# Two layers of windowed attention and gated MLP run as one six-stage pipeline instead of four phases

### Which function is being tuned?

```python
x = x + _layernorm(_L0_attn_ref(_layernorm(x), ...))       # token attention
x = x + _layernorm(_L0_ffn_ref(_layernorm(x), ...))        # the change is here
x = x + _layernorm(_L1_attn_ref(_layernorm(x), ...))       # latent attention
x = x + _layernorm(_L1_ffn_ref(_layernorm(x), ...))        # mixture of experts

def _layer(x, wqkv, qs, ksc, wo, lg, lb, w1, b1, w2, b2):  # _L0_ffn_ref calls it for l in 0, 1
    h = shift_token(x)               # upper half of the features from the token before
    q, k, v = to_heads(split(h @ wqkv))                    # 8 heads of 64
    q, k = rotary_xpos(l2norm(q) * qs, l2norm(k) * ksc)
    x = x + merge(local_attention(q, k, v)) @ wo           # window 64, softmax
    h = layer_norm(shift_token(x)) * lg + lb
    a, g = split(h @ w1 + b1)                              # 341 columns each
    return x + (a * gelu(g)) @ w2 + b2
```

### Which lines change?

The eight pairs of layer and sequence become items of one stream. Between the two layers one place of the stream is left empty. Each step now has six stages: `ahead`, `front`, `back`, `done`, the gated MLP of one sequence (`gone`), and in layer 1 the closing normalisation (`past`). TensorE makes the shifted input of every item. The gated products are 256 tokens wide instead of 512. The latent weights are split in the one step numbered `between`.

```diff
-        steps = [tuple(at(s - stage) for stage in range(4)) for s in range(n_seq + 3)]   # per layer
+        items = [Item(k, n_seq) for k in range(LAYERS * n_seq)]
+        at_position = {item.number: item for item in items}            # number = k + layer: one hole
+        steps = [tuple(at_position.get(s - stage) for stage in range(6)) for s in range(LAYERS * n_seq + 5)]
+        between, closing = hole + 1, len(steps) - 1
-    a_order, b_order, c_order = ["KT", "S0", "P0", "Y0"], ["QT", "Y1", "S1"], ["K", "P1", "Q"]
-    short_order = ["yT0", "V0", "V1", "yT1", "zT", "out"]
+    a_order, b_order, c_order = ["KT", "S0", "P0", "Y0"], ["QT", "Y1", "mA", "S1"], ["K", "P1", "mG", "Q"]
+    short_order = ["mS", "yT0", "V0", "mX", "V1", "zT", "yT1", "mO", "out"]
```

TensorE's order in a step, with the lines that are new marked:

```diff
                     if front:
                         projected("K", front)
+                    if gone:
+                        shift_up(gone)
                     if back:
                         transposed("KT", back, ...)
+                    if gone:
+                        short.wait_drained(pe, "mS", gone)
                     if done:
                         y_transposed(0, done)
                     if front:
                         values_projected(0, front)
                     if back:
                         transposed("QT", back, ...)
                     if done:
                         probs_transposed(1, done)
+                    if gone:
+                        turn_shifted(gone)
                     if back:
                         masked(0, back)
                         scores(0, back)
                     if done:
                         attended(1, done)
+                    if gone:
+                        hidden_products("mG", gone)
                     if front:
                         values_projected(1, front)
+                    if gone:
+                        hidden_products("mA", gone)
                     if front:
                         projected("Q", front)
+                    if ahead:
+                        turn_input(ahead)
                     if done:
                         y_transposed(1, done)
                     if back:
                         masked(1, back)
                         scores(1, back)
-                    if ahead:
-                        turn_input(ahead)
+                    if gone:
+                        gated_output(ahead, done, gone)
                     if back:
                         probs_transposed(0, back)
                     if done:
                         output(done, range(TILES))
                     if back:
                         attended(0, back)
```

VectorE's and ScalarE's orders, likewise:

```diff
 VectorE
                     if back:
                         add_sin("Q", back)
+                    if gone:
+                        take_shifted(gone)                  # copy, bn_stats, bn_aggr
+                    if past and past.layer:
+                        gated.moments(dve, "y", past, gated.ended(past, z))
                     if front:
                         keys_measured(front)
+                    if gone:
+                        scale_shifted(gone)
...
+                    if s == between:
+                        tables(1)
+                    if past and past.layer:
+                        gated.scaled(dve, "y", past, gated.ended(past, z))
+                    if gone:
+                        low_shifted(gone)
                     if back:
                         maxima(0, back)
                     if done:
                         normalised(1, done)
...
+                    if gone:
+                        multiply_gates(gone)
                     if back:
                         maxima(1, back)
...
+                    if gone:
+                        add_gated(gone)
 ScalarE
+                    if s == between:
+                        next_weights.set_high(act, range(3))
...
                     if front:
                         values_taken(0, front)
+                    if gone:
+                        take_shifted(gone)
                     if back:
                         exps(0, back)
+                    if gone:
+                        gelus(gone)
                     if front:
                         values_taken(1, front)
+                    if s == between:
+                        next_weights.set_high(act, range(3, 6))
-                    if done:
-                        y_taken(1, done)
                     if front:
                         squared_("Q", front)
                     if ahead:
                         halve_input(ahead)
+                    if done:
+                        y_taken(1, done)
                     if front:
                         raw_taken("Q", front)
                     if back:
                         exps(1, back)
```

More of the change, by code:

```diff
@@ new lines, in open_dve, with __init__, before, below @@
+        self.scaled(dve, self.starting)
+class Item(Seq):
+    def __init__(self, k, n_seq):
+        self.k, self.n_seq = k, n_seq
+        self.layer, self.index = k // n_seq, k % n_seq
+        self.number, self.parity, self.of = k + self.layer, k % 2, LAYERS * n_seq + 1
+        self.first, self.second, self.last = k == 0, k == 1, k == LAYERS * n_seq - 1
+    def before(self):
+        return Item(self.k - 1, self.n_seq)
+    def below(self):
+        return Item(self.k - self.n_seq, self.n_seq)
+    def tiles(self, whole):
+        return whole[:, self.index * TILES:(self.index + 1) * TILES, :]
+    def tile(self, whole, t):
+        return whole[:, self.index * TILES + t, :]
@@ L395, with __init__ @@
 class GatedEntry:
-    def __init__(self, nc, ctx, c, x, n_pairs, layer, same=None):
+    def __init__(self, nc, ctx, c, x, n_seq):
         def sb(name, shape):
[L400 to L436, removed]
+            return ctx.enter_context(nc.sbuf_tensor("m_" + name, shape, F32))
+        def sem(name):
+            return ctx.enter_context(nc.semaphore("m_" + name))
@@ L437, in moments, with residual @@
+    def residual(self, pool, item):
+        pool.wait_ge(self.scaled_["y"], self.place("y", item))
+        self.nc.gpsimd.tensor_tensor(item.tiles(self.x), item.tiles(self.x), self.out["y"][:, :, :], ALU.add)\
+            .then_inc(self.updated, 1)
+    def moments(self, dve, which, item, tiles):
+        nc, n = self.nc, self.place(which, item)
+        for t in range(TILES):
             ins = nc.vector.bn_stats(self.groups[which][:, t], tiles[t])
-        ins.then_inc(measured.sem, 1)
-        wait_apart(nc, dve, self.c, measured.sem, measured.done(which + "stats", seq), 1 if which else 0)
@@ L447, in scaled @@
+    def scaled(self, dve, which, item, tiles):
+        n = self.place(which, item)
+        dve.wait_ge(self.rooted[which], n)
+        for t in range(TILES):
             ins = self.nc.vector.tensor_scalar(self.out[which][:, t], tiles[t], self.mv[which][:, t, 0:1],
                                                self.rstd[which][:, t:t + 1], ALU.subtract, ALU.mult)
-        ins.then_inc(self.vec.sem, 1)
-    def shifted(self, seq):
-        return [self.shift.h[seq.parity][:, t] for t in range(QUAD)]
@@ L454, in measure_shifted, with shifted @@
[L454 to L464, removed]
+        ins.then_inc(self.scaled_[which], 1)
+    def shifted(self):
+        return [self.h[:, t] for t in range(TILES)]
@@ L466, in close_pool, with ended, wait_updated @@
+    def ended(self, item, z):
+        return [(self.z_last if item.last else item.tiles(z))[:, t] for t in range(TILES)]
+    def wait_updated(self, eng, item):
+        eng.wait_ge(self.updated, self.place("y", item))
     def close_pool(self, pool):
@@ L2027, in ffn_layers @@
[L2027 to L2029 removed]
+        table, masks, hT, hT_halves = room.table, room.masks, room.hT, room.hT_halves
+        raw, squares, swapped, turned, length = room.raw, room.squares, room.swapped, room.turned, room.length
+        tiny, inv, v, v_mid, top, bias = room.tiny, room.inv, room.v, room.v_mid, room.top, room.bias
@@ new lines, in low_half @@
+                def low_half(ahead):
+                    pool.wait_ge(h_high, ahead.k + 1)
+                    hT_halves.set_low((slice(None), slice(None)), hT[:, :]).then_inc(h_low, 1)
+                for u in range(2):
+                    nc.gpsimd.memset(v[u][:, :, :, HD:ONES], 1.0).then_inc(setup, 1)
+                nc.gpsimd.memset(hT[:, 0:1], 0.0).then_inc(setup, 1)
+                nc.gpsimd.memset(tiny[:, :], 1e-24).then_inc(setup, 1)
+                for s, (ahead, front, back, done, gone, past) in enumerate(steps):
+                    if ahead and ahead.second:
+                        leaving_stage.close_pool(pool)
+                    if ahead and ahead.layer == 0 and not ahead.first:
+                        entry.rsqrt(pool, ahead)
+                    if gone:
+                        gated.rsqrt(pool, "", gone)
+                    if past and past.layer:
+                        gated.rsqrt(pool, "y", past)
```

(116 more changed lines are left out.)

1235 lines of the change are left out of this document (451 added, 784 removed).

### What does the profiler show before the change?

How to read it: one execution, slowest core, us unless ns; L and a number is a source line. 1 busy time by engine, 2 the same in 40 slices (tenths; PEclk the granted TensorE clock), 3 DMA queues, 4 the chain that set the end, 5 groups by cost and what they waited for, 6 DMA issues and landing times. The chain is left out here.

```text
span 569.2 us, 12063 instructions; the slowest of 8 cores (561.0 to 569.2 us)
## 1 busy us (share of the span) xinstructions
PE 487.1 (86%) x4589; PEld 403.0 (71%) x4619; DVE 374.1 (66%) x904; ACT 365.6 (64%) x875; POOL 267.1 (47%) x284
## 2 busy tenths in 40 slices
PE   7888888865679987796799879699999999999995
PEld 3566666654458876675588767588788887889995
DVE  3486768866867765639787754627566567747764
ACT  3698988863468866355868754278867857543341
POOL 4127583145966941339777611245375534421210
PEclk8798989997879998977989999989999999999998
DMA  5600000005111010000000100040000000000000
GB/s 128 189 21 2 2 2 1 3 1 161 29 29 29 2 37 3 1 1 19 20 2 20 34 6 1 16 133 2 2 1 1 2 1 3 2 2 1 11 10 18
DMA packets 14330, 13.49 MB, mean 24 GB/s; under 512 B 4034, under 2 KB 11970, under 8 KB 14146
## 3 DMA queue, kind: packets, MB, share of 16 engines
q1 hardware_dynamic: 14274, 12.72, 8.4%
HBM read 9.02 MB, written 0.52 MB: 17 GB/s over the span
## 5 line engine op out<-in xcount | busy, mean ns | idle before, releaser
L2303 ACT ACTIVATE l_probs<-l_act,l_neg_max 128x256 f32<-128x256 f32 (+1 forms) x128 | 52.1, 428 | 30.1 <-DVE l_neg_max L2232 28.2
L2205 POOL TENSOR_TENSOR l_probs<-l_probs,l_sums 128x512 f32<-128x512 f32 x48 | 49.1, 1042 | 24.8 <-DVE l_sums L2256 24.7
L770 DVE SCALAR_TENSOR_TENSOR t_probs<-t_tanh_qk,token_pack_sb,t_dve 128x512 f32<-128x512 f32 x48 | 33.5, 739 | 28.1 <-ACT t_tanh_qk L894 28.1
L2232 DVE TENSOR_REDUCE l_neg_max<-l_act 128x2 f32<-128x512 f32 (+1 forms) x48 | 30.6, 679 | 18.7 <-PE l_act L2424 9.4
L2695 ACT ACTIVATE e_hT<-l_act 128x512 f32<-128x512 f32 x32 | 19.1, 597 | 32.7 <-PE l_act L176 32.7
L964 PE MATMUL t_act<-t_qk,t_q_kept 32*128 32x256 f32 (+1 forms) x256 | 30.8, 364 | 9.6 <-DVE t_probs L770 6.1
L2241 DVE COPY l_pT<-l_dve 128x512 f32<-128x512 f32 x48 | 30.7, 681 | 7.0 <-PE l_dve L2387 7.0
L1247 POOL TENSOR_TENSOR w_invQ<-w_lengthsQ,minus_half 128x16 f32<-128x16 f32 x8 | 30.3, 3782 | 8.9 <-DVE w_lengthsQ L1339 8.6
L894 ACT ACTIVATE t_tanh_qk<-t_act,t_inv_beta 128x512 f32<-128x512 f32 x48 | 30.8, 705 | 3.9 <-PE t_act L964 3.6
L964 PEld LDWEIGHTS t_act<-t_qk,t_q_kept 32*128 32x128 f32 x256 | 22.0, 203 | 14.7 <-ACT t_tanh_qk L894 5.6
L1516 ACT ACTIVATE w_probs<-f_a,w_bias,w_invQ 128x128 f32<-128x128 f32 x64 | 23.3, 469 | 11.7 <-DVE w_bias L1370 11.7
(11 more groups left out here) (334 smaller groups left out, 1605.0 us busy)
## 6 DMA issues: line engine op xcount, KB each, us to landing
w_v_mid<-w_v SPq DMA_DIRECT2D x16, 130.0 KB, 2.3
wqkv_sb<-L_ffn_wqkv SPq DMA_DIRECT2D x2, 768.0 KB, 9.1
kv_up_sb<-L_attn_w_kv_up SPq DMA_DIRECT2D x1, 1024.0 KB, 5.0
e_sb<-L_ffn_w SPq DMA_DIRECT2D x1, 1024.0 KB, 5.4
e_sb<-L_ffn_w SPq DMA_DIRECT2D x8, 128.0 KB, 5.1
w_sb<-L_ffn_w SPq DMA_DIRECT2D x2, 341.0 KB, 9.2
wo_sb<-L_ffn_wo SPq DMA_DIRECT2D x2, 256.0 KB, 9.6
wq_sb<-L_attn_w_q SPq DMA_DIRECT2D x1, 512.0 KB, 6.2
```

The costliest lines, as they stand in the source:

```text
L770: nc.vector.scalar_tensor_tensor(probs[:, j % SLOTS, :], tanh_qk[:, j % TANHS, :], alpha, to_dve.bank("bil" + name, back)[:, :], ALU.mult, ...
L2205: nc.gpsimd.tensor_tensor(p, p, sums[:, at, 0:len(hs)].unsqueeze(2) .broadcast_to((P, len(hs), P * (t + 1))), ALU.mult).then_inc(divided.s ...
L2232: nc.vector.tensor_reduce(neg_max[:, units.index(name), 0:len(hs)], to_act.bank("s" + name, back)[:, :].rearrange("p (h j) -> p h j", h=le ...
L2303: ins = nc.scalar.activation(probs[:, at % SLOTS, s * width:(s + 1) * width], bank[:, s * width:(s + 1) * width], ACT.Exp, bias=neg_max[:, ...
```

### How long did it take before?

| what | value |
|---|---|
| time, median of 3 runs | 570.11 us (569.58 to 570.36) |
| the profiled execution | 571.37 us |
| span of its slowest core | 569.2 us |
| PE busy | 487.1 us (86%) |
| DVE busy | 374.1 us (66%) |
| ACT busy | 365.6 us (64%) |
| POOL busy | 267.1 us (47%) |
| granted TensorE clock, median of the two dies | 0.945 and 0.948 |

### Did it help?

The edit cost 8.6% of the run time.

| | before | after |
|---|---|---|
| time, median | 570.22 us (569.58 to 570.36) | 619.73 us (618.62 to 639.96) |
| ratio | | 1.0864 (95% interval 1.0841 to 1.0888) |
| profiled execution | 571.37 us | 618.62 us |
| span of its slowest core | 569.2 us | 616.8 us |
| both layers, first squared K to the first copy of the latent stage | 230.6 us | 279.1 us |

One of the four executions of the changed kernel, 639.96 us, was disturbed: the ratio leaves it out, the median of 619.73 us counts it, and without it the median is 619.00 us, so differences taken from 619.73 us may be 0.7 us too large. The changed kernel is 49.5 us slower. The two layers are 48.5 us longer, so the loss lies in them. 35.1 us of it is time in which TensorE does nothing, and 13.4 us is more busy time.

What follows compares the result with a forecast made beforehand. The full attention step was taken as bound by TensorE, ScalarE second. 19.9 us saved between the layers, less 15.1 us added to two full steps and layer 1's drain step, gave 4.8 us faster: 565.3 us, range 559 to 573.

Steps and rivals of the forecast that it cites:

- three long stretches: Layer 0's drain step (15.1 us), last out-stage with MLP (32.4) and two-step refill of layer 1 (32.0), 79.4 us together.
- I take 23 us: Full step with an MLP item: TensorE and ScalarE about 20 to 22 us plus some waits; two such steps grow 5.1 us each.
- a stretch of 16 us: Attention before the change: TensorE busy 15.47 of 16 us at full clock, ScalarE second at 13.50.
- 20.5, 16.5 and 22.5 us: Three steps replacing drain, MLP and refill between the layers, estimated from their longest engine, 59.5 us in all.
- The gain of 19.9 us: Between the layers: 79.4 us of drain, MLP and refill become three steps of 59.5 us.
- The drain step of layer 1: Layer 1's drain step takes in MLP work and grows by 4.9 us.
- The two table loads on ScalarE: Attention step with MLP: exponentials before and behind the gelus bring two loads of 1.28 us, beside some 2 us gelu and copies.
- The first three steps and the closing: First three steps, and layer 1's closing where two MLP items follow each other: left unchanged.
- The other side: First exponentials wait 3.5 us for the shifted item; mixed steps take 1.5 to 2 us more, about 574 us; slower 0.25.

### Why was the prediction wrong?

**What was forecast.** 4.8 us faster (565.3 us), from three long stretches replaced by three shorter steps, less what the MLP adds to the other steps. Measured: 49.5 us slower.

**The main cause.** In a step that holds attention and an MLP item, the item's handovers (tiles that one engine finishes and the next one waits for) stand in the same in-order queues as the attention's, and the engines wait for each other in series. TensorE's waits for tiles of the MLP item rose from 6.1 to 50.5 us over the steps that changed. Its time without work in the two layers rose by 35.1 us of their 48.5. Two runs show that these waits are on the path. With only the shifted item's transpose moved behind the first scores, the same work and the same loads, the kernel took 607.90 us, 11.8 us less. With only the table loads gone (Identity for Gelu) it took 605.19 us, 14.5 us less. Both together took 599.07 us, 20.7 us less. About 29 us over the kernel before stay even then (599.07 less 570.22). In that trace the two layers are 28.0 us longer than before the change, and 22.8 us of this is still time in which TensorE has no work (63.8 us against 41.0). It waits 35.8 us for MLP tiles there. So the trace puts most of the rest down to the same waits, but no run removed them, and this part is argued and not shown.

**The step that failed: "I take 23 us" for a full step with an MLP item.** It measured 30.7 us in layer 0 and 31.5 us in layer 1. The work was not what failed. I had put TensorE and ScalarE at 20 to 22 us. TensorE is busy 23.4 us in the first at a granted clock of 0.94, and 21.9 us at 1.00 in the same step of the kernel without table loads; ScalarE is busy 20.7 us. The item's own share of TensorE, put at 4 to 4.5 us at full clock, was 5.3 us there (21.85 less 16.55). VectorE, which the sum left out, is busy 21.0 us. I treated the step as bounded by its fullest engine plus a little, since the attention alone had run so, 16.55 us busy in 17.9 us:

```profile
189.60:207.50 17.90, 16.55 (x176) 14.22 (x177) 14.96 (x21) 14.28 (x28) 13.22 (x7) 1.00 0.10 24
```

This row, one full step before the change (columns: TensorE, its weight loads, VectorE, ScalarE, GpSimd, clock, DMA share, GB/s), also has VectorE as the second engine, 14.96 us. I had named ScalarE, from a stretch of 16 us that lies across two steps.

But the item brings its own chain: shift product, copy and moments on VectorE, root on GpSimd, scaling, transpose, copy on ScalarE, low half, gate product, gelus, multiplication, second product. TensorE stood 2.95 us before that transpose and 2.98 us before the Q projection, in one step. The wait of the Q projection was for the gelus.

**"20.5, 16.5 and 22.5 us" for the three steps in the middle.** The same fault, larger: 26.9, 23.8 and 32.6 us, 83.4 us from mark to mark where 59.5 was said. The gain of 19.9 us became a loss of 4.0 us. The drain step of layer 1, put at 20 us, took 29.9 us. These misses, 23.9 us in the middle, 16.2 us in the two full steps and 9.9 us in this one, are 50.0 of the 54.4 us between the forecast and the measured time.

**The two table loads on ScalarE.** They were counted as busy time of an engine with room. They lengthened the path: the two layers hold 13 loads of 1.28 us against 3, and without them 14.5 us came back. Some of this is the clock, see below, so it is the effect of the loads and not their own time. The Trainium skill, in "ScalarE: Activation LUTs", section "Table sets: the hidden batching unit", tells authors to do all activations of one set before those of the next. The trace agrees, since the steps that hold both alternate between exponentials and gelus, with 13 loads in seven steps. The section "What ACT_TABLE_LOAD costs" gives 1283 ns for the load, as here, and 2.66 us for a switch with its drain. Thirteen switches would be 34.6 us by that page, an estimate. The run gives 14.5 us for all of them, and in the timeline a load starts where the exponentials end (206.85) and the gelus start 1.29 us behind it (208.14), with no drain beside it. The measurement decides.

**The clock was taken as full.** TensorE's clock was granted at 1.00 in the full step before, and at 0.94 and 0.89 in the two full steps with an MLP item. After the wait of 2.98 us the granted clock was 0.54 from 209.3 to 211.0 us and 0.53 to 213.0 us: 1.2 GHz, the lower of its two levels, instead of 2.4. Products of 512 columns started 0.43 us apart there, and 0.23 us apart at full clock. So a wait costs again behind it. TensorE's busy time in the two layers rose by 13.4 us while the mean clock fell from 0.91 to 0.87. Without the table loads the clock was 0.91 again and the rise 6.2 us. From that I estimate that about 7 us of the 13.4 are the clock; the other 6 stay at equal clock, which the narrower products may explain, but no run separates them. The Trainium skill, "TensorE: Matmul & The Clock Gate", section "HAM oscillation — how this bites in real kernels", describes such a loss when waits come back in every pass of a loop. The rows agree in kind: 0.54 behind a wait of 2.98 us, in a step whose mean is 0.94.

**The first three steps and the closing as unchanged.** Of the first three, two took 23.3 and 19.9 us against 21.6 and 18.8 us; layer 1's step without MLP took 20.3 us against 18.8 us. Putting the attention's old order back, on the kernel with the late transpose and no table loads, shortened two of these steps by 4.0 us together but moved that kernel by 1.2 us only, within the spread of its executions. The closing was right: 28.2 us after 29.2 us.

**The other side was named, and too small.** I gave a wait of ScalarE's first exponentials for the shifted item as the way to a slower kernel, 3.5 us late, and 574 us. That wait is real; moving it was worth 11.8 us. What I left out is that the gelus behind it hold the Q projection, because both use PSUM bank c in turn, and the gated product holds the second scores in the same way through bank b. Changing the order in these banks alone did not help. With the Q projection ahead of the gates, bank b released early and the MLP at the end of each step, the kernel took 629.90 us: the gates then waited 16.9 us for the raw Q copy, and the layer-0 full step took 34.9 us. So the shared banks pass the wait on. No run gave the MLP banks of its own, so what sharing them costs is open.

**Interleaving as such.** The Trainium skill, "Perfetto Trace Analysis", section "Optimization Strategy", says that interleaving regimes with different busy engines may help. Here TensorE was the busiest engine in both regimes: before the change it was busy 15.47 of 16 us in the attention and 14.15 of 18 us in the MLP. Before the change a separate MLP pass over four sequences, the leaving attention stage included, took 32.4 us. In the stream each item lengthened a step by 12.9 us (17.9 to 30.7) and by 13.6 us (17.9 to 31.5) in the two full steps.

### What carries over to other kernels?

Before merging a phase into a pipeline, count its handovers, not only its busy time: write the order of every engine for one merged step and follow each wait to the job that stands in front of its producer. A step may have every engine under 80% busy and no room, as here with 23.4 us of TensorE in 30.8. Here a long chain was cheaper apart, where two sequences share each pass of it, than with one sequence in each step (570.2 against 619.7 us). That the sharing is the reason was not tested. When a wait is moved, look in the new trace for the tile that TensorE waits for next, before calling it gained.

### What did the runs show of the hardware?

Small VectorE operations took much longer beside GpSimd's products. Two rows of VectorE's timeline after the change, from the first mixed step:

```profile
196.31 1.30 DVE L1368 TENSOR_TENSOR w_lengthsK<-w_lengthsK,w_tiny 128x16 f32<-128x16 f32 x1
...
198.67 1.54 DVE L487 TENSOR_SCALAR m_xn<-m_h,m_mv,m_rstd 128x128 f32<-128x128 f32 x2
```

The first takes 0.17 us in most other steps. The second, a pair, took 1.54 us in all four steps in which an MLP item meets a K projection, and 0.60 us in the other four. GpSimd was running its products of the swapped keys at that time (196.31, for 3.56 us, two instructions; its two products of the swapped queries take 2.5 us). The kernel before shows it too: there the first operation took 0.17 us in most steps and up to 1.24 us in a few, so it is no effect of the change alone. The Trainium skill, "SBUF — State Buffer", section "SBUF: two separate sides", says that VectorE and GpSimd share one port pair, and that for VectorE operations with two inputs in SBUF or in a mode that uses both ports one of the engines waits for the whole instruction of the other. The rows agree. So VectorE's part of the item's chain, which gates TensorE's transpose at 200.35, is about 2 us longer in that step than its operations alone (1.13 and 0.94 us). No run moved these products, so what this costs the kernel is not shown.
